# Windowed attention on one core: a reordering of GpSimd's, VectorE's and TensorE's work within a tile step

### What does this kernel compute?

```python
def _layer(x, wqkv, qs, ksc, wo, lg, lb, w1, b1, w2, b2):
    h = shift_token(x)
    q, k, v = split(h @ wqkv)                     # 8 heads of 64
    q = l2norm(q) * qs
    k = l2norm(k) * ksc
    q, k = rotary_xpos(q, k)                      # q*cos*scale + rotate_half(q)*sin*scale, k with 1/scale
    o = local_attention(q, k, v)                  # window 64 and the one before it, masked, softmax
    x = x + o @ wo
    h = layernorm(shift_token(x)) * lg + lb
    a, g = split(h @ w1 + b1)
    return x + (a * gelu(g)) @ w2 + b2
x = x + attention(x); x = layernorm(x)            # the first block
...
for l in range(2): y = _layer(y, ...)             # the second block, DEPTH = 2
x = layernorm(x + y)
```

### What does the change do?

GpSimd now takes the clamp and the power of the square sums first in a step, ahead of adding the keys and copying h, instead of behind them. VectorE's "low" half rotation, which stood between the maxima and the biases, now stands between the "whole" and the "high" one, behind the addition to x. On TensorE the four mask products of the scores now wait only for the exponentials of the tile before; the waits for the copied queries and keys, with one more semaphore increment, follow behind them.

```diff
 # gpsimd
         def step(n, b, t, there):
+            if there(POW_LAG):
+                clamp(*back(n, t, POW_LAG))
+                norms(*back(n, t, POW_LAG))
             if there(KADD_LAG):
                 add_keys(*back(n, t, KADD_LAG))
-            if there(POW_LAG):
-                clamp(*back(n, t, POW_LAG))
             if there(H_LAG):
                 copy_h(n, b, t)
-            if there(POW_LAG):
-                norms(*back(n, t, POW_LAG))
             if there(KADD_LAG):
                 scale_keys(*back(n, t, KADD_LAG))
 # tensor
         def scores(n, t):
-            pe.wait_ge(qT_ready.sem, qT_ready.tile(n, t, 1))
-            pe.wait_ge(kT_ready.sem, kT_ready.tile(n, t, 1))
             for r in range(2):
                 pe.wait_ge(exp_ready[r].sem, exp_ready[r].tile(n, t - 1, PAIRS))
             pe.sem_inc(passed, 1)
...
                     pe.matmul(ps[W * c:W * c + W, S_BANK + r, :], identb[rows, rows],
                               maskb[rows, 0 if t == 0 else 1, c].rearrange("p a s -> p (a s)"), start=True, stop=False)
+            pe.wait_ge(qT_ready.sem, qT_ready.tile(n, t, 1))
+            pe.wait_ge(kT_ready.sem, kT_ready.tile(n, t, 1))
+            pe.sem_inc(passed, 1)
 # vector
             if there(MAX_LAG):
                 maxima(*back(n, t, MAX_LAG))
-            if there(ROT_LAG):
-                rotate(*back(n, t, ROT_LAG), "low")
-            if there(MAX_LAG):
                 biases(*back(n, t, MAX_LAG))
             if there(OUT_LAG):
                 on, ot = back(n, t, OUT_LAG)
                 add_x(on, b + (t - OUT_LAG) // TT, ot)
             if there(ROT_LAG):
-                rotate(*back(n, t, ROT_LAG), "whole", "high")
+                rotate(*back(n, t, ROT_LAG), "whole", "low", "high")
```

### What does the profiler show before the change?

How to read it: one execution, slowest core, us unless ns; L and a number is a source line. 1 busy time by engine, 2 the same in 40 slices (tenths; PEclk the granted TensorE clock), 3 DMA queues, 4 the chain that set the end, 5 groups by cost and what they waited for, 6 DMA issues and landing times.

```text
span 1140.8 us, 28265 instructions
## 1 busy us (share of the span) xinstructions
PE 1037.9 (91%) x8896; PEld 626.0 (55%) x8896; DVE 898.2 (79%) x1416; ACT 781.0 (68%) x2012; POOL 590.4 (52%) x541
## 2 busy tenths in 40 slices
PE   4799999999998887999999979996999999997995
PEld 2445454554553334766666665433666666666442
DVE  1658778787786667999999975656899999995785
ACT  2565666666655547999999983225999999996344
POOL 4001111011011177999999962107999999993222
PEclk8899999999999998999999999998999999999998
DMA  6000000000000010111111111001111111110001
GB/s 178 1 10 2 10 11 0 10 0 10 10 0 1 2 47 14 36 34 32 33 32 33 31 28 41 1 0 47 30 30 37 28 37 28 37 28 20 0 28 47
DMA packets 62067, 28.63 MB, mean 25 GB/s; under 512 B 41099, under 2 KB 52149, under 8 KB 62005
## 3 DMA queue, kind: packets, MB, share of 16 engines
q1 hardware_dynamic: 62004, 27.86, 11.4%
HBM read 8.82 MB, written 2.10 MB: 10 GB/s over the span
## 4 chain that ended last, share of the span: by engine, by line
PE 39%; DVE 29%; issue 18%; ACT 8%; DMA 2%; POOL 2%; DVEq 1%; SPq 1%; ACTq 0%; POOLq 0%
DVE b_probs L1565 10%; PE ps_b L1347 6%; PE ps_a L412 5%; DVE b_ss L1539 5%; PE ps_a L391 5%; PE ps_a L415 4%; ACT b_probs L1443 4%; DVE b_rc L1534 4%; PE ps_a L402 4%; PE ps_b L1356 4%; DVE a_nmax L712 3%; PE ps_a L378 2%; PE ps_b L1199 2%; PE ps_a L369 2%; ACT a_probs L600 2%
## 5 line engine op out<-in xcount | busy, mean ns | idle before, releaser
L1443 ACT ACTIVATE b_probs<-ps_b,b_bias,b_rn 128x128 f32<-128x128 f32 x512 | 226.6, 463 | 22.7 <-DVE b_bias L1553 22.7
L712 DVE TENSOR_REDUCE a_nmax<-ps_a 128x2 fp32r<-128x1024 f32 x128 | 156.1, 1220 | 84.3 <-PE ps_a L391 70.1
L600 ACT ACTIVATE a_probs<-ps_a 128x512 f32<-128x512 f32 x256 | 144.8, 600 | 98.2 <-PE ps_a L402 96.9
L1115 POOL TENSOR_TENSOR b_rn<-b_rn,b_mhalf 128x16 f32<-128x16 f32 x64 | 188.0, 2938 | 0.7 <-POOL b_rn L1110 0.7
L282 POOL TENSOR_TENSOR a_og<-a_outs,a_rden 128x512 f32<-128x512 f32 x16 | 20.5, 1279 | 245.1 <-DVE a_rden L759 245.1
L1565 DVE TENSOR_TENSOR b_probs<-b_probs,b_rden 128x512 f32<-128x512 f32 x128 | 141.4, 1145 | 2.2
L1199 PE MATMUL ps_b<-b_wqkv,b_hT 128*128 128x512 f32 x256 | 125.3, 613 | 4.3 <-DVE b_rs L1532 4.3
L402 PE MATMUL ps_a<-a_qT,a_kT 97*128 97x512 f32 x256 | 108.4, 464 | 4.1 <-ACT a_probs L600 2.8
L1443 ACT ACTIVATION_READ_ACCUMULATOR b_probs<-ps_b,b_bias,b_rn 128x1 f32 x512 | 106.8, 209 | 0.0
L1121 POOL TENSOR_TENSOR b_qk<-b_rc,b_rs 128x512 f32<-128x512 f32 x64 | 81.5, 1273 | 47.7 <-DVE b_rs L1532 46.6
L391 PE MATMUL ps_a<-a_kT,a_qT 96*128 96x512 f32 x256 | 91.8, 440 | 9.8 <-DVE a_nmax L712 8.3
(11 more groups left out here) (122 smaller groups left out, 2250.1 us busy)
## 6 DMA issues: line engine op xcount, KB each, us to landing
b_vmix<-b_v SPq DMA_DIRECT2D x128, 128.0 KB, 2.3
a_qT<-a_nmax SPq DMA_DIRECT2D x256, 0.5 KB, 2.0
a_xstage<-in_x SPq DMA_DIRECT2D x8, 256.0 KB, 2.9
out_x<-xtok SPq DMA_DIRECT2D x8, 256.0 KB, 2.3
b_wqkv<-in_wqkv SPq DMA_DIRECT2D x2, 768.0 KB, 5.5
c_w<-in_w SPq DMA_DIRECT2D x2, 341.0 KB
b_xpos<-in_xpos SPq DMA_DIRECT2D x1, 512.0 KB, 7.3
b_wo<-in_lwo SPq DMA_DIRECT2D x2, 256.0 KB, 5.6
```

Source lines behind the costliest of these rows:

```text
L600: act.activation(probs[:, h // G, h % G, t, :], ps[:, ST_BANK + i % NST, :], ACT.Exp, scale=SM_SCALE).then_inc(exp_ready.sem, 1)
L712: dve.tensor_reduce(nmax[:, h, 2 * half:2 * half + 2], ps[:, S_BANK:S_BANK + 2, :], AX_X, ALU.max, negate=True).then_inc(max_ready.sem, 1)
L1115: pool.tensor_tensor(rn[:, t, :], rn[:, t, :], mhalf[:], ALU.pow).then_inc(rn_link.sem, 1)
L1443: act.activation(probs[:, t % 2, e, :], ps[:, S_BANK + r, a * P:(a + 1) * P], ACT.Exp, scale=rn[:, t, h:h + 1], bias=bias[:, t % 2, e:e + ...
```

### How fast was the old version?

| what | before |
|---|---|
| time, median of 3 runs | 1141.86 us (1139.31 to 1142.99) |
| profiled execution's own time | 1142.56 us |
| its span in the profile | 1140.8 us |
| TensorE busy | 1037.9 us (91%) |
| VectorE busy | 898.2 us (79%) |
| ScalarE busy | 781.0 us (68%) |
| GpSimd busy | 590.4 us (52%) |
| mean granted TensorE clock | 0.977 |

### Faster or slower?

Run time went up by 1.3%.

The changed kernel took 1155.43 us (median of 5, 1154.61 to 1158.18) against 1141.77 us for the kernel before on the same chips: 1.0126 times the time, 95% interval 1.0108 to 1.0144. It is slower by 13.7 us. The profiled execution has a span of 1156.4 us, 15.6 us over that of before, and a mean granted TensorE clock of 0.976 (before 0.977), so the clock explains none of it.

A forecast was written before the change was run, and what follows sets the result against it. It took the loop through TensorE, lengthened to 8.3 us against a step of 8.16, to bind; 0.15 to 0.25 us more in some 54 steps, taken as 9 us, gave 1151 us, range 1134 to 1160.

The forecast's parts named there:

- its sum: Steps with both an addition and a rotation: 0.15 to 0.25 us more in some 54, 8 to 13 us, 9 taken.
- the loop: TensorE's projections, addition to x, rotation, next projection: 7.7 us, with the low half's 0.6 becoming 8.3 and binding.
- The divisions: On VectorE: 2.36 us beside GpSimd's additions, 1.29 with GpSimd idle; most of that 1.07 us should come off its work.
- Where that went: On VectorE: the time saved by the divisions would be spent waiting for the scores and the output projection.
- The masks: On TensorE: no gain, as it runs to the scores without waiting for keys or queries; extra semaphore step may cost a little.
- The way to the other side: Earlier keys and exponentials shorten TensorE's part of the loop: step 7.9 us, 0.25 less in 54 steps, 1128 us; faster 0.2.
- the forecast's sign: Whole kernel: slower, given a chance of 0.68, against 0.2 for faster and 0.12 for the same.

### Why was the prediction right, and where its sum was short?

The main cause of the measured 13.7 us: the low half of the rotation was put behind the addition to x, into the loop that runs from the projection of queries and keys through the output projection, the addition and the three rotation products to the next projection. From the addition to the end of the rotation it takes 3.06 us instead of 2.46, and the step went from 8.14 to 8.38 us, in some 54 steps. With the low half's move alone, in the kernel before, the time was 1159.4 us and the step 8.41; with the product by cosines (the whole rotation) taken out from behind the addition, in the changed kernel, it was 1144.2 us and 8.18.

There is a rival that the prediction did not name. The low half had filled the time in which VectorE waits for its own maxima before it makes the biases from them; moved away, it leaves a pause of 0.29 us in each step. With the low half's move alone this pause explains the loss as well as the loop does, because VectorE was still at work for 150.9 of 160 us there, and its sum and the loop's come out alike. In the changed kernel the pause is not what binds: VectorE waits 0.30 us more behind it, for the output projection, the rotation ends 0.05 or 0.06 us before the next projection in each of the 16 steps between 500 and 640 us, and with the whole rotation moved in front of the addition the pause stayed at 0.28 us and the step fell all the same.

The divisions: the prediction expected most of 1.07 us a step to come off VectorE's work when GpSimd's additions no longer ran beside them, but its power. That is what came: 1.31 us a pair instead of 2.36, and 53 us less work for VectorE. Only the neighbour differs a little: in the changed kernel the divisions run beside the clamp (524.28 to 524.95), and the power begins at 525.13, 0.30 us before they end.

Where that went: the prediction said that VectorE would wait for the scores and the output projection with the time saved. It waits 0.75 us a step for the scores, 0.30 for the output projection, and the 0.29 between its own maxima and the biases. Over a stretch of 160 us its work fell from 155.8 to 132.0 us, while the steps grew longer.

The size: the prediction took 9 us out of 8 to 13 and measured were 13.7. The term that was short is the loop, given as 8.3 us against a step of 8.16. Its part from the projection to the addition was counted from the first product at 528.36; from the first weight load at 528.25, in the line below of the kernel before, it is 5.27 us, and 5.26 in the changed kernel.

```profile
528.25 0.30 PEld L1199 LDWEIGHTS ps_b<-b_wqkv,b_hT 128*128 128x128 f32 x2
```

With 3.06 behind it and 0.05 for the hand-over the loop is 8.37 us, and that is the step shown of the changed kernel: by the mean over 20 steps 0.24 us more than before, at the top of the 0.15 to 0.25 that the sum allowed. Counted in this way the loop of the kernel before was 7.78 us, 0.36 below its step of 8.14, which is why 0.60 us more in the loop cost only 0.24 in the step. The 0.7 us that 54 such steps leave of the 13.7 were not traced.

The masks: the prediction gave them nothing, because TensorE waited for neither keys nor queries there. With the masks behind the wait again the changed kernel took 1156.9 us at the same step of 8.38, against 1155.4.

The way to the other side was that earlier keys and exponentials would shorten TensorE's part of the loop. They didn't: projection to addition is 5.26 us, as before, and TensorE still waits 0.35 us in a step for GpSimd's keys.

What the prediction did not see is that the parts lean on one another. With the power first alone the kernel took 1170.5 us, slower than with the whole change, though the divisions were fast. GpSimd's addition of the keys then fell on the tiny product that makes the biases: it lasted 0.73 us instead of 0.16 and ended 0.02 us behind GpSimd's, in a loop of 8.67 us from rotation to rotation. This is read from the timeline; no run takes the collision away and leaves all else. Moving the low half brings the biases forward to 0.33 us before that addition. So the move that costs the changed kernel its 13.7 us also spares it a larger loss; with the low half moved, the power and the masks together are worth at most the 4 us between 1159.4 and 1155.4, with intervals that overlap. The prediction was right for its reason: the forecast's sign rested on the loop through TensorE, and that loop binds in the changed kernel.

### What carries over to other kernels?

When an engine is nearly always busy, freeing it is worth only the distance to the next loop; so sum the loops through several engines, with their hand-overs, before and after, and ask what each move puts behind the instruction that waits last. Work that waits for nothing belongs in front of such a wait: 1.22 us of rotation in front of the addition instead of behind it gave back 11 of 13.7 us. Ask as well what wait a moved instruction had filled where it stood. And when additions are moved out of one collision, look at what they then run beside, tiny instructions included; parts of a change that guard one another can't be judged singly.

### What did the runs show of the hardware?

A VectorE product of 128x8 numbers with both operands in SBUF, 0.16 us with GpSimd idle, took 0.58, 0.73 and 1.00 us when it began inside a GpSimd product or sum over 128x512, and ended 0.02 us after it in each of the steps read here. GpSimd's power over 128x16, 2.9 to 3.2 us long, does not hold VectorE's two-operand products so. With the power first and the low half in its old place the power began at 530.86 and lasted to 534.02; the pair of divisions from 530.53 to 531.85 took 1.32 us, where it takes 1.29 with GpSimd idle. In the kernel before, the biases' product ran in the middle of the power (531.67 to 534.59), at 533.27, in 0.16 us.

The Trainium skill, "SBUF — State Buffer", section "Who interferes with whom", says that a VectorE instruction with two SBUF inputs contends with a GpSimd instruction that reads SBUF, because its second input comes through a read interface that the two share, that this sharing is an exclusive lock, and that the order of issue decides who blocks. With that rule the traces agree for GpSimd's additions and products, behind whose end the biases' product ended by 0.02 us. For the power they don't: it takes its operands from SBUF too, and the biases' product that began inside it in the kernel before did not wait for its end.
